# A two-graph transformer kernel: four groups in flight, dense units dealt to attention steps, and probabilities scaled on GpSimd

## The chip, the core and the metric

One core of one Trainium2 chip runs the program. The metric is device time in microseconds. TensorE is PE, VectorE DVE, ScalarE ACT, GpSimd POOL, and SyncE, which issues the DMAs, SP. All five take their instructions in the order written and meet through semaphores.

## The reference

32 graphs of S = 256 nodes and H = 256 features pass one transformer layer with 8 heads of 32 and an adjacency mask:

```
nx = layernorm(x, ln1)
q, k, v = nx @ Wq + bq, nx @ Wk + bk, nx @ Wv + bv
attn = softmax(where(adj, q k^T / sqrt(32), -1e9))
x = x + (attn @ v) @ Wo + bo
out = x + gelu(layernorm(x, ln2) @ W1 + b1) @ W2 + b2      # 256 -> 1024 -> 256
```

## The kernel before

Two graphs form a group (512 tokens), 16 groups in all. Every dense product is made of three products of fp32r halves: hi x hi, hi x lo, lo x hi, where lo is the value less its rounded hi. The loop body of iteration j works on three groups at once: attention, Wo, LN2 and W1 of group j-1, LN1, QK and V of group j, and W2 of group j-2. Iterations 0 to 17; the first and last ones leave out what has no group.

Attention has 16 steps, one head of one graph each. In a step PE makes two score products (`scores`, L376), DVE adds the mask and takes the row maximum into probs (`maxima`, L743), ACT takes the exponential and sums the rows (`exps`, L586), PE transposes the 256x256 block in four pieces (`turn`, L392), and ACT or DVE copies it out of its bank (`copy_turned`, L596, L753). Four steps form a quad, whose heads PE multiplies with V (`values`, L408). The row sums are used after that: DVE inverts those of a quad (L760) and widens them (`invert`, L764), PE transposes them (`turn_inverse`, L419, the units RT0 to RT3), ACT copies them (L602), and DVE multiplies the quad's output by them (`normalise`, L774). ACT and DVE or POOL split the result into attn_hi and attn_lo (L609, L781, L940).

Dense units each fill one of three PSUM banks (`DENSE_BANK`, L40): two Wo and V units of 12 products of 128x256, four QK (two m of q and k for each half of the heads) and eight W1 units of 6 products of 128x512 (L360, L504), transposes of both norms (L447, L457), and W2 as 32 pieces of 3 products (L435). The pieces of W2 stand between the steps of attention by the table `MLP_UNITS` (L52); QK, V, Wo and the LN2 transposes follow the steps, then W1 with four steps' scores of the next group between. In the W1 stretch ACT makes the gelu into a ring of two buffers (L647), DVE rounds it to hid_hi (L827) and makes half of hid_lo (L830), POOL the other half (L990).

POOL also seeds `result` with x_mid + b2 (L948), adds bo to x_mid (L965), normalises LN1 (L958), widens the mask (L974) and takes the inverse deviations (L932, L935). DVE adds Wo's output to x_mid and takes its statistics (`add_attention`, L812 to L717). SP issues, in this order in the loop: x_mid's load (L309), the mask's (L313), two stores of the result (L318), norm1's load (L323), and 32 small copies that stack q and k for the score products (`fill_stack`, L286).

A wait count is held in program order: an instruction that waits holds everything behind it on its engine.

## Time and profile before

| | |
|---|---|
| median of 3 runs | 929.67 us (928.73 to 929.78) |
| span of the profiled execution | 929.1 us |
| PE busy | 863.2 us, 93% of the span |
| DVE busy | 733.1 us, 79% |
| ACT busy | 594.6 us, 64% |
| POOL busy | 333.1 us, 36% |
| granted TensorE clock, mean | 0.989 |

The profile and the times of the runs come from separate executions; the span reaches from the first to the last instruction of the profiled one, which is told by its span alone. Busy means that an instruction of the engine is under way; idle time in front of an instruction is put down to what released it.

### The profile page before, as it was taken

How to read it: one execution, taken by the hardware profiler on the slowest of the kernel's cores; microseconds unless marked ns; L12 is line 12 of the kernel's file. 1: busy time of each engine (PE TensorE's matmuls, PEld its weight loads, DVE VectorE, ACT ScalarE, POOL GpSimd, SP SyncE). 2: the span in 40 equal slices, each digit the busy share in tenths (PEclk: the TensorE clock that was granted, in tenths of full speed). 3: DMA queues.
4: the chain of work that ended last, by engine and by line, in shares of the span. 5: the costliest groups of instructions: out<-in, count | busy, mean ns of one | idle time of the engine just before them, and what ended most of it. 6: DMA issues, size and time to landing. Idle time of an engine off the chain costs nothing.

```text
span 929.1 us, 22034 instructions
## 1 busy us (share of the span) xinstructions
PE 863.2 (93%) x6460; PEld 750.8 (81%) x6460; DVE 733.1 (79%) x2105; ACT 594.6 (64%) x1602; POOL 333.1 (36%) x309
## 2 busy tenths in 40 slices
PE   4679999999999999999999999999999999999978
PEld 4558888888888878888887888888888888888857
DVE  3577978888797888879788887888888797887854
ACT  1385767668576765857677585767748576675832
POOL 1422617144161613426152342615225161432312
PEclk9899999999999999999999999999999999999979
DMA  6636345271734518163361816337081542707100
GB/s 198 150 84 145 78 118 127 58 171 40 174 80 104 139 45 181 40 161 93 92 151 35 191 40 148 94 89 165 21 197 47 135 108 76 175 16 175 54 12 23
DMA packets 77873, 98.24 MB, mean 106 GB/s; under 512 B 17936, under 2 KB 44816, under 8 KB 77840
## 3 DMA queue, kind: packets, MB, share of 16 engines
q1 hardware_dynamic: 77840, 97.83, 42.8%
q8 instruction: 17, 0.28, 0.1%
q14 instruction: 16, 0.13, 0.0%
HBM read 22.29 MB, written 8.39 MB: 33 GB/s over the span
## 4 chain that ended last, share of the span: by engine, by line
PE 85%; DVE 8%; issue 3%; SPq 2%; DMA 1%; ACT 1%; DVEq 0%; POOL 0%; POOLq 0%; ACTq 0%
PE dense L504 19%; PE dense L360 19%; PE dense L435 17%; PE pt_bank L392 10%; PE pv_bank L408 7%; PE score_bank L376 7%; DVE inv_wide L764 4%; SPq L286 2%; DVE probs L743 2%; PE dense L419 2%; PE dense L447 2%; PE dense L457 1%; DVE probs_t L753 1%; DMA probs<-in_wq 1%; PE pv_bank L347 0%
## 5 line engine op out<-in xcount | busy, mean ns | idle before, releaser
L586 ACT ACTIVATE probs<-probs,neg_max 128x256 f32<-128x256 f32 x512 | 254.2, 500 | 5.3 <-DVE neg_max L743 5.1
L743 DVE CUSTOM_DVE_ANT_0 probs<-score_bank,mask_add 128x256 f32<-128x256 f32 x512 | 192.7, 418 | 49.1 <-PE pt_bank L392 43.8
L435 PE MATMUL dense<-w_hi,hid_hi 128*128 128x256 f32 x512 | 162.5, 317 | 0.0
L392 PE MATMUL pt_bank<-ident,probs 128*128 128x128 f32 x1024 | 155.2, 274 | 1.1 <-DVE probs_t L753 1.1
L435 PE MATMUL dense<-w_hi,hid_lo 128*128 128x256 f32 x512 | 144.5, 282 | 0.0
L435 PE MATMUL dense<-w_lo,hid_hi 128*128 128x256 f32 x512 | 144.4, 282 | 0.0
L647 ACT ACTIVATE hidden<-dense,b_col 128x512 f32<-128x512 f32 x128 | 88.3, 690 | 86.3 <-PE dense L504 55.7
L990 POOL TENSOR_TENSOR hid_lo<-hidden,hid_hi 128x512 fp32r<-128x512 f32 x64 | 82.5, 1289 | 166.0 <-DVE hid_hi L827 166.0
L376 PE MATMUL score_bank<-stack 128*128 128x256 f32 x512 | 107.3, 297 | 22.8 <-DVE neg_max L743 14.3
L392 PEld LDWEIGHTS pt_bank<-ident,probs 128*128 128x128 f32 x1024 | 118.0, 141 | 10.5 <-issue 5.3
L376 PEld LDWEIGHTS score_bank<-stack 128*128 128x128 f32 x512 | 80.9, 191 | 44.5 <-DVE neg_max L743 21.6
L827 DVE CAST hid_hi<-hidden 128x512 fp32r<-128x512 f32 x128 | 85.3, 667 | 28.5 <-ACT hidden L647 27.3
L504 PE MATMUL dense<-attn_hi,w_hi 128*128 128x512 f32 x256 | 102.8, 402 | 0.7 <-ACT attn_hi L621 0.7
L504 PE MATMUL dense<-attn_hi,w_lo 128*128 128x512 f32 x256 | 101.1, 395 | 0.0
L596 ACT COPY probs_t<-pt_bank 128x512 f32<-128x512 f32 x128 | 74.3, 580 | 41.8 <-PE pt_bank L392 41.8
L435 PEld LDWEIGHTS dense<-w_lo,hid_hi 128*128 128x128 f32 x512 | 97.8, 191 | 0.6
L435 PEld LDWEIGHTS dense<-w_hi,hid_hi 128*128 128x128 f32 x512 | 97.3, 190 | 0.6
L435 PEld LDWEIGHTS dense<-w_hi,hid_lo 128*128 128x128 f32 x512 | 97.0, 190 | 0.0
L586 ACT ACTIVATION_READ_ACCUMULATOR probs<-probs,neg_max 128x1 f32 x512 | 97.0, 190 | 0.0
L940 POOL TENSOR_TENSOR attn_lo<-attn,attn_hi 128x256 fp32r<-128x256 f32 x32 | 23.6, 737 | 187.1 <-ACT attn_hi L609 187.1
L753 DVE COPY probs_t<-pt_bank 128x512 f32<-128x512 f32 x128 | 87.6, 684 | 3.7 <-PE pt_bank L392 3.4
L932 POOL TENSOR_SCALAR var<-moments 128x2 f32<-128x2 f32 (+1 forms) x48 | 13.9, 289 | 188.9 <-DVE moments L717 183.0
(98 smaller groups left out, 1920.5 us busy)
## 6 DMA issues: line engine op xcount, KB each, us to landing
stack<-proj SPq DMA_DIRECT2D x512, 128.0 KB, 2.4
norm<-in_x SPq DMA_DIRECT2D x16, 512.0 KB, 3.7
x_mid<-in_x SPq DMA_DIRECT2D x16, 512.0 KB, 3.7
out<-result SPq DMA_DIRECT2D x32, 256.0 KB, 2.2
probs_t<-in_w SPq DMA_DIRECT2D x2, 1024.0 KB, 9.7
adj_u<-in_adj SPq DMA_DIRECT2D x16, 128.0 KB, 3.5
probs<-in_wq SPq DMA_DIRECT2D x1, 256.0 KB, 6.0
probs<-in_wk SPq DMA_DIRECT2D x1, 256.0 KB, 6.2
```

The source lines that it names most:

```text
L360: last = pe.matmul(bank, lhs(a, c), rhs(b, c), start=(c == 0 and n == 0), stop=(c == KC - 1 and n == 2))
L376: last = pe.matmul(score_bank[t % 2][:, S * q:S * q + S], stack[:, 0, h, S * b + P * q:S * b + P * q + P], stack[:, 1, h, S * b:S * b + S] ...
L392: last = pe.transpose(pt_bank[t % 2][:, S * k + P * q:S * k + P * q + P], probs[:, t % 4, q, P * k:P * k + P], ident[:])
L435: last = pe.matmul(bank_of(unit)[:, H * u:H * u + H], hid[a][:, piece, P * tile:P * tile + P], split["w2"][b][:, piece, :], start=(piece = ...
L504: last = pe.matmul(bank_of(unit)[:], w[a][:, k, P * f:P * f + P], ln2[b][:, k, :], start=(n == 0), stop=(n == 3 * KC - 1))
L586: nc.scalar.activation(probs[:, t % 4, q, :], probs[:, t % 4, q, :], ACT.Exp, bias=neg_max[:, t, q:q + 1], scale=-1.0, accum_out=row_sum[: ...
L596: nc.scalar.copy(probs_t[:, t % 8, :], pt_bank[t % 2][:]).then_inc(pt_by_act, 1)
L647: nc.scalar.activation(hidden[:, f % 2, :], bank_of(unit)[:], ACT.Gelu, bias=b1_col[:, f:f + 1], scale=1.0).then_inc(read[plan.bank(unit)], 1)
L743: nc.vector.tensor_tensor_reduce(probs[:, t % 4, q, :], score_bank[t % 2][:, S * q:S * q + S], mask_add[:, QT * b + q, :], -SCALE, HUGE, A ...
L753: nc.vector.tensor_copy(probs_t[:, t % 8, :], pt_bank[t % 2][:]).then_inc(pt_by_dve, 1)
L827: nc.vector.tensor_copy(hid_hi[:, f, :], hidden[:, f % 2, :]).then_inc(hid_hi_ready, 1)
L990: nc.gpsimd.tensor_tensor(hid_lo[:, f, :], hidden[:, f % 2, :], hid_hi[:, f, :].bitcast(F32), ALU.subtract).then_inc(hid_lo_by_pool, 1)
```

## The change

The body of iteration j now works on four groups: LN1 and QK of group j, attention and V of group j-1, Wo, LN2 and W1 of group j-2, W2 of group j-3. Iterations run from 0 to 18. The dense units stand in the steps: Wo in steps 0 and 1, V in 2 and 3, the LN2 transposes in 5 and 6, the LN1 transposes in 7 and 8, QK in 9, 10, 14 and 15, W2's pieces in 4 to 8 and 11 to 13. After the steps come the eight W1 units, with the last two transposes, the last quad and the next group's first scores between them. The order of heads changes: heads 0 to 3 of both graphs, then 4 to 7.

The row sums are inverted per step on DVE (`invert`), and POOL multiplies each probs block by them (`scale_probs`), two instructions per step, before PE transposes it. The units RT0 to RT3, inv_wide, inv_t and attn go. ACT and DVE split the quad's output straight from its bank. x_mid, result, their loads, stores and adds are split in halves of one graph. DVE copies 6 of 16 transposed blocks where it copied 8, and makes hid_lo for 3 of 8 units where it made 4; the gelu ring has three buffers, two of which hold norm2 in between.

```diff
-DENSE_BANK = {
-    "W2_0": 1, "W2_1": 2, "RT0": 0, "LN1T0": 1, "RT1": 0, "LN1T1": 1, "RT2": 0, "QK0": 1, "QK1": 2, "RT3": 0,
-    "Wo0": 1, "QK2": 0, "Wo1": 2, "V0": 1, "V1": 2, "LN2T0": 1, "LN2T1": 2, "QK3": 0,
-    "W1_0": 1, "W1_1": 2, "W1_2": 0, "W1_3": 1, "W1_4": 2, "W1_5": 0, "W1_6": 2, "W1_7": 0,
...
+DENSE = {
+    "Wo0": (0, 2), "Wo1": (1, 2), "V0": (2, 1), "V1": (0, 1), "W2_0": (1, 3), "LN2T0": (2, 2), "LN2T1": (0, 2),
+    "LN1T0": (2, 0), "LN1T1": (0, 0), "QK0": (2, 0), "QK1": (0, 0), "W2_1": (1, 3), "QK2": (2, 0), "QK3": (0, 0),
+    "W1_0": (1, 2), "W1_1": (2, 2), "W1_2": (0, 2), "W1_3": (1, 2), "W1_4": (2, 2), "W1_5": (0, 2), "W1_6": (1, 2),
+    "W1_7": (2, 2),
 }
...
-COPIED_BY_ACT = (0, 2, 5, 7, 9, 11, 13, 15)
+COPIED_BY_DVE = (3, 4, 6, 8, 11, 13)
-MLP_UNITS = (4, 4, 2, 2, 2, 2, 2, 1, 2, 2, 2, 1, 2, 1, 2, 1)
+MLP_PIECES = (0, 0, 0, 0, 4, 3, 3, 3, 3, 0, 0, 5, 5, 6, 0, 0)
+HIDDEN_RING = 3
+HID_LO_BY_DVE = (1, 4, 7)
...
+            def load_x_mid(j, b):
+                wait(sp, norm2_ready, TILES * (j - 2) + QT * (b + 1))
+                carried(sp)
+                wait(sp, result_seeded[b], j - 1)
+                carried(sp)
+                sp.dma_start(x_mid[:, QT * b:QT * b + QT], x_dram[:, bass.ds((j - 1) * TILES + QT * b, QT)]
+                             ).then_inc(x_mid_in[b], 16)
...
+                if plan.has(j, 3):
+                    store(j, 0)
...
-                    wait(sp, scores_ready, STEPS * j)
+                    fill_stack(j, 0)
+                if plan.has(j, 1):
+                    load_x_mid(j, 0)
+                if plan.has(j, 3):
+                    store(j, 1)
+                if plan.has(j, 1):
+                    load_x_mid(j, 1)
+                if plan.has(j, 0):
+                    fill_stack(j, 1)
+                if plan.has(j, -1):
+                    wait(sp, mask_ready, j + 1)
                     carried(sp)
...
-            def turn_inverse(j, quad):
-                unit = f"RT{quad}"
-                wait(pe, wide_ready, QUADS * (j - 1) + quad + 1)
-                wait_free(pe, j, unit)
-                for q in range(QT):
-                    last = pe.transpose(bank_of(unit)[:, P * q:P * q + P],
-                                        inv_wide[:, q].rearrange("p g d -> p (g d)"), ident[:])
-                last.then_inc(filled[plan.bank(unit)], 1)
...
+            def dense_first(j, t):
+                if plan.has(j, 2) and t in (0, 1):
+                    project_out(j, t)
+                if plan.has(j, 1) and t in (2, 3):
+                    project_v(j, t - 2)
+                if plan.has(j, 2) and t in (5, 6):
+                    turn_norm2(j, t - 5)
+                if plan.has(j, 0) and t in (7, 8):
+                    turn_norm1(j, t - 7)
+                if plan.has(j, 0) and t in (9, 10):
+                    project(j, t - 9)
+            def dense_second(j, t, pieces):
+                if plan.has(j, 3):
+                    for n in range(pieces, pieces + MLP_PIECES[t]):
+                        mlp_out(j, n)
+                if plan.has(j, 0) and t in (14, 15):
+                    project(j, t - 12)
...
+                    if attends and t + 1 < STEPS:
+                        scores(j - 1, t + 1)
...
+                    dense_first(j, t)
...
+                    if attends and t >= 2:
+                        turn(j, t - 2)
+                    dense_second(j, t, sum(MLP_PIECES[:t]))
+                    if attends and t in (6, 10, 14):
+                        values(j, (t - 6) // 4)
...
+                    if attends and f == 0:
+                        turn(j, 14)
+                    if attends and f == 2:
+                        turn(j, 15)
+                    if attends and f == 4:
+                        values(j, 3)
+                    if now and f == 6:
+                        scores(j, 0)
...
-            def copy_inverse(j, quad):
-                unit = f"RT{quad}"
-                wait_filled(act, j, unit)
-                wait(act, attn_ready, QUADS * (j - 1) + quad - 1)
-                nc.scalar.copy(inv_t[:, quad % 2, :], bank_of(unit)[:, 0:S]).then_inc(read[plan.bank(unit)], 1)
...
+            def invert(j, t):
+                wait(dve, exps_ready, 2 * (STEPS * (j - 1) + t + 1))
+                nc.vector.reciprocal(row_inv[:, t, :], row_sum[:, t, :]).then_inc(inv_ready, 1)
...
-            def invert(j, quad):
-                a = j - 1
-                wait(dve, wide_ready, QUADS * a + quad)
-                wait(dve, probs_ready, 2 * (STEPS * a + 4 * quad + 4))
-                nc.vector.reciprocal(row_inv[:], row_sum[:, 4 * quad:4 * quad + 4, :]).then_inc(inv_ready, 1)
-                if quad > 0:
-                    wait_filled(dve, j, f"RT{quad - 1}")
-                wait(dve, inv_ready, QUADS * a + quad + 1)
...
-            def normalise(j, quad):
-                wait(dve, pv_done, QUADS * (j - 1) + quad + 1)
-                wait_read(dve, j, f"RT{quad}")
-                wait(dve, attn_hi_ready, QUADS * (j - 1) + quad - 1)
-                if quad in (2, 3):
-                    wait(dve, attn_lo_by_pool, KC * (j - 1) + quad - 1)
-                nc.vector.tensor_tensor(attn[:, quad % 2, :], pv_bank[:, S * (quad % 2):S * (quad % 2) + S],
-                                        inv_t[:, quad % 2, :], ALU.mult).then_inc(attn_ready, 1)
...
+                    if attends and t >= 1:
+                        invert(j, t - 1)
+                    if attends and t + 1 < STEPS:
+                        maxima(j - 1, t + 1)
+                    if before and t in (1, 2):
+                        add_attention(j, t - 1)
+                    if before and t in (3, 4):
+                        ln2_normalise(j, t - 3)
+                    if before and t in (6, 7):
+                        split_norm2(j, t - 6)
+                    if attends and t in (8, 12):
+                        split_attn(j, (t - 8) // 4)
+                    if now and t in (8, 9):
+                        split_norm1(j, t - 8)
+                    if last and t == 9:
                         add_mlp(j, 0)
+                    if now and t in (10, 11):
+                        split_proj(j, t - 10)
+                    if plan.has(j, -1) and t in (12, 13):
+                        ln1_statistics(j + 1, 2 * (t - 12))
+                        ln1_statistics(j + 1, 2 * (t - 12) + 1)
+                    if last and t == 14:
+                        add_mlp(j, 1)
+                    if now and t == 15:
+                        split_proj(j, 2)
+                    if attends and t >= 2:
+                        copy_turned(j, t - 2)
...
+            def scale_probs(j, t):
+                wait(pool, inv_ready, STEPS * (j - 1) + t + 1)
+                carried(pool)
+                for q in range(QT):
+                    last = nc.gpsimd.tensor_scalar(probs[:, t % 4, q, :], probs[:, t % 4, q, :],
+                                                   row_inv[:, t, q:q + 1], 1.0, ALU.mult, ALU.mult)
+                last.then_inc(probs_ready, 1)
+            def bias_x_mid(group, b):
+                wait(pool, x_mid_in[b], 16 * (group + 1))
+                tiles = x_mid[:, QT * b:QT * b + QT, :]
+                nc.gpsimd.tensor_tensor(tiles, tiles, bo_all[:].unsqueeze(1).broadcast_to([P, QT, H]),
+                                        ALU.add).then_inc(x_biased[b], 1)
...
+                    if attends and t >= 1:
+                        scale_probs(j, t - 1)
+                    if before and t == 0:
+                        bias_x_mid(j - 2, 1)
+                    if now and t in (0, 1, 4, 5) and not (isinstance(j, int) and j == 0):
+                        ln1_normalise(j, (0, 1, 4, 5).index(t))
+                    if before and t in (2, 3):
+                        ln2_deviation(j, t - 2)
+                    if before and t == 11:
+                        seed_result(j, 0)
+                    if attends and t == 14:
+                        if isinstance(j, int) and j == 1:
+                            pool.wait_ge(biases_ready, 3)
+                        bias_x_mid(j - 1, 0)
+                if attends:
+                    scale_probs(j, 15)
```

How instructions move, at three places. Names of units in the waits: filled and read count the uses of a dense bank.

DVE at the end of W1 and of the iteration. Before (L827, L830 round a gelu, L743 is a step's maximum):

```order
L830 TENSOR_TENSOR hid_lo<-hidden,hid_hi 128x512 [waits hid_hi_ready]
L827 CAST hid_hi<-hidden 128x512 [waits read2]
L743 ISA probs,neg_max<-score_bank,mask_add 128x256 [waits scores_ready,pt_filled]
L743 ISA neg_max 128x1
L743 ISA probs,neg_max<-score_bank,mask_add 128x256
L743 ISA neg_max 128x1
L827 CAST hid_hi<-hidden 128x512 [waits read0]
L830 TENSOR_TENSOR hid_lo<-hidden,hid_hi 128x512 [waits hid_hi_ready]
```

and of the change (L752, L755 and L678 are the same three):

```order
L752 CAST hid_hi<-hidden 128x512 [waits read1]
L752 CAST hid_hi<-hidden 128x512 [waits read2]
L755 TENSOR_TENSOR hid_lo<-hidden,hid_hi 128x512 [waits hid_hi_ready]
L678 ISA probs,neg_max<-score_bank,mask_add 128x256 [waits pt_filled,mask_ready,scores_ready]
L678 ISA neg_max 128x1
L678 ISA probs,neg_max<-score_bank,mask_add 128x256
L678 ISA neg_max 128x1
```

The maxima of the next group's first steps stood before and between the rounding; the first of them now stands behind all of it, and the others in the next iteration's steps.

DVE in steps 8 and 9 of the change (L704 makes a norm1_lo, which frees the LN1 bank for QK0; before, these stood in steps 11 and 14 and QK0 behind step 15):

```order
L704 TENSOR_TENSOR norm_lo<-dense,norm_hi 128x512 [waits norm1_hi_ready]
L692 COPY probs_t<-pt_bank 128x512 [waits pv_done,pt_filled]
L684 RECIPROCAL row_inv<-row_sum 128x2 [waits exps_ready]
L678 ISA probs,neg_max<-score_bank,mask_add 128x256 [waits scores_ready,pt_filled]
L678 ISA neg_max 128x1
L678 ISA probs,neg_max<-score_bank,mask_add 128x256
L678 ISA neg_max 128x1
L704 TENSOR_TENSOR norm_lo<-dense,norm_hi 128x512 [waits norm1_hi_ready]
```

The second norm1_lo stands behind the reciprocal and the maxima of its step.

SP in the loop, before:

```order
L309 DMA x_mid<-in_x 128x4x256
L313 ISA [waits mask_ready]
L313 DMA adj_u<-in_adj 128x4x256
...
L323 DMA norm<-in_x 128x4x256
...
L286 DMA stack<-proj 32x2x512 [waits read2]
L286 DMA stack<-proj 32x2x512 x15
```

and of the change, where L285 loads half of x_mid:

```order
L298 DMA stack<-proj 32x2x512 [waits read0]
L298 DMA stack<-proj 32x2x512 x15
L79 ISA
L285 ISA [waits norm2_ready,result_seeded0]
L285 DMA x_mid<-in_x 128x2x256
```

The first half of x_mid is now loaded behind 16 of the stack's copies of the same iteration; POOL adds bo to it (L877, step 14) ahead of its scalings of steps 14 and 15.

## Rows read from the trace of the kernel before

**Rows 1.** The page: busy time, share of the span and instructions of each engine.

```profile
PE 863.2 (93%) x6460; PEld 750.8 (81%) x6460; DVE 733.1 (79%) x2105; ACT 594.6 (64%) x1602; POOL 333.1 (36%) x309
```

**Rows 2.** POOL's x_mid add, 100 to 800 us: ns min/median/max, first and last start.

```profile
L965 POOL TENSOR_TENSOR x_mid<-x_mid,bo_all x13: 2358/2364/2370, 105.7 to 761.8; 128x1024 f32<-128x1024 f32 x13
```

**Rows 3.** Waits of PE in one period, 433.8 to 488.5 us: total, times, longest.

```profile
PE score_bank L376 <- DVE neg_max L743: 0.9, 1, 0.9
```

**Rows 4.** Timeline of PE around two transposes of the inverse (start, duration, idle before).

```profile
436.31 0.44 PE L419 MATMUL dense<-ident,inv_wide 128*128 128x128 f32 x2 [1.25 <-DVE inv_wide L764]
...
443.49 0.38 PE L419 MATMUL dense<-ident,inv_wide 128*128 128x128 f32 x2
443.80 1.07 PE L408 MATMUL pv_bank<-probs_t,v_nat 128*32 128x256 f32 x16
```

**Rows 5.** Timeline of PE: a step's transposes, a QK unit, half a group of Wo.

```profile
438.45 0.60 PE L392 MATMUL pt_bank<-ident,probs 128*128 128x128 f32 x4
...
439.01 0.29 PE L435 MATMUL dense<-w_lo,hid_hi 128*128 128x256 f32 x1
...
457.59 0.40 PE L360 MATMUL dense<-norm_hi,wq_hi 128*128 128x512 f32 x1
...
458.98 0.28 PE L360 MATMUL dense<-wo_hi,attn_hi 128*128 128x256 f32 x1
...
460.41 0.28 PE L360 MATMUL dense<-wv_hi,norm_hi 128*128 128x256 f32 x1
```

**Rows 6.** Timelines at the end of W1: PE's next unit, DVE's last rounding, POOL's seeding.

```profile
477.55 0.28 PE L435 MATMUL dense<-w_hi,hid_hi 128*128 128x256 f32 x1
478.47 0.88 DVE L827 CAST hid_hi<-hidden 128x512 fp32r<-128x512 f32 x1
479.39 2.78 DVE L830 TENSOR_TENSOR hid_lo<-hidden,hid_hi 128x512 fp32r<-128x512 f32 x1
482.10 0.41 DVE L743 CUSTOM_DVE_ANT_0 probs<-score_bank,mask_add 128x256 f32<-128x256 f32 x1
482.79 0.42 DVE L743 CUSTOM_DVE_ANT_0 probs<-score_bank,mask_add 128x256 f32<-128x256 f32 x1
479.03 2.59 POOL L948 TENSOR_TENSOR result<-x_mid,b_all 128x1024 f32<-128x1024 f32 x1
```

**Rows 7.** Timeline of DVE: one residual add, first and last piece.

```profile
457.84 0.68 DVE L812 TENSOR_TENSOR x_mid<-dense,x_mid 128x512 f32<-128x512 f32 x1
...
459.23 0.41 DVE L717 BATCH_NORM_AGGREGATE moments<-stats 128x2 f32<-128x6 f32 x2
```

**Rows 8.** Groups of POOL by line and shape: count, busy us, mean ns, idle before.

```profile
L958 POOL TENSOR_SCALAR norm<-norm,moments,rstd 128x256 f32<-128x256 f32 x60 | 72.7, 1223 | 3.3 <-POOL rstd L935 3.3
...
L974 POOL TENSOR_SCALAR mask_add<-adj_u 128x1024 f32<-128x1024 uint8 x16 | 16.7, 1045 | 10.7 <-DMA adj_u<-in_adj 9.3
...
L932 POOL TENSOR_SCALAR var<-moments 128x2 f32<-128x2 f32 x32 | 6.1, 192 | 180.7 <-DVE moments L717 180.7
```

**Rows 9.** SP's queue in one period, and DMA issues of the page (us to landing).

```profile
456.73 20.84 SPq L286 DMA_DIRECT2D stack<-proj  x32
...
x_mid<-in_x SPq DMA_DIRECT2D x16, 512.0 KB, 3.7
out<-result SPq DMA_DIRECT2D x32, 256.0 KB, 2.2
```

**Rows 10.** Timelines: first scores; last gelu of iterations 1, 15 and 16.

```profile
37.35 1.42 PE L376 MATMUL score_bank<-stack 128*128 128x256 f32 x4
...
95.08 0.69 ACT L647 ACTIVATE hidden<-dense,b_col 128x512 f32<-128x512 f32 x1 [0.58 <-PE dense L504]
...
860.39 0.69 ACT L647 ACTIVATE hidden<-dense,b_col 128x512 f32<-128x512 f32 x1 [0.92 <-PE dense L504]
...
914.22 0.69 ACT L647 ACTIVATE hidden<-dense,b_col 128x512 f32<-128x512 f32 x1 [0.67 <-PE dense L504]
```

**Rows 11.** Groups of DVE: the reciprocal of a quad's row sums.

```profile
L760 DVE RECIPROCAL row_inv<-row_sum 128x8 f32<-128x8 f32 x64 | 12.7, 198 | 5.3 <-ACT probs L586 5.3
```

More of the change, by code:

```diff
@@ L506, in mlp_in @@
[L506 removed]
+                three(bank_of(unit)[:], lambda a, k: w[a][:, k, P * f:P * f + P], lambda b, k: ln2[b][:, k, :],
+                      filled[plan.bank(unit)])
+            def dense_first(j, t):
[9 more added lines that the diff above has]
+                    project(j, t - 9)
@@ L643, in gelu @@
                 wait_filled(act, j, unit)
-                lo_ready, count = hid_lo_count(j - 1, f)
-                wait(act, lo_ready, count - 1)
-                nc.scalar.activation(hidden[:, f % 2, :], bank_of(unit)[:], ACT.Gelu, bias=b1_col[:, f:f + 1],
-                                     scale=1.0).then_inc(read[plan.bank(unit)], 1)
+                if f >= HIDDEN_RING:
+                    wait_hid_lo(act, j - 2, f - HIDDEN_RING)
+                nc.scalar.activation(hidden[:, f % HIDDEN_RING, :], bank_of(unit)[:], ACT.Gelu,
+                                     bias=b1_col[:, f:f + 1], scale=1.0).then_inc(read[plan.bank(unit)], 1)
             def body(j):
-                now, before = plan.has(j, 0), plan.has(j, 1)
+                now, attends, before = plan.has(j, 0), plan.has(j, 1), plan.has(j, 2)
                 if isinstance(j, int) and j == 0:
@@ L833, in body @@
+                if f in HID_LO_BY_DVE:
+                    wait(dve, hid_hi_ready, FC * (j - 2) + f + 1)
+                    nc.vector.tensor_tensor(hid_lo[:, f, :], hidden[:, f % HIDDEN_RING, :],
+                                            hid_hi[:, f, :].bitcast(F32), ALU.subtract).then_inc(hid_lo_by_dve, 1)
             def body(j):
-                now, before, two_before = (plan.has(j, back) for back in (0, 1, 2))
+                now, attends, before, last = (plan.has(j, back) for back in (0, 1, 2, 3))
```

472 lines of the change are left out of this document (179 added, 293 removed).

## The prediction

> **What bounds the kernel now.** I read the page first: PE is busy 93% of the span, DVE 79%, POOL 36% [rows 1]. An average does not say what a stage waits for, so next comes the period. GpSimd's add to x_mid comes once a group, and its 13 starts between 105.7 and 761.8 us lie 54.7 us apart [rows 2]. In one such period PE is idle in two places: 0.9 us before a score product, for a row maximum on DVE [rows 3], and 1.25 us before the first transpose of the inverted row sums, for DVE [rows 4]. So PE's stream takes 54.7 - 2.2 = 52.5 us, and only work taken from that stream or a removed wait can gain; every new PE wait costs in full, about 13 times over.
>
> **What is removed.** PE loses 8 transposes of the inverse per group. Three of the four pairs take 0.31 us, start to start; the fourth takes 0.44 us [rows 4]: 1.4 us. The stream becomes 51.1 us. The two waits of before, 2.2 us, go in their old form; what is late next follows below. DVE loses the widening copy, the scaling of the heads' output and two of its eight bank copies, and gains a reciprocal per step, at most 0.20 us each (the 128x8 form) [rows 11]; ACT swaps one small copy for another. Neither is near its limit, so I price their totals at nothing, and only their place in a chain counts. PE at 51.1 us covers them.
>
> **What a scaling on GpSimd costs.** No row shows it. Below: GpSimd's TENSOR_SCALAR with constants takes 192 ns for 2 columns and 1045 ns for 1024 [rows 8], a slope of 0.83 ns, so 0.40 us for 256 columns. Above: the normalisation of the same 128x256 f32 shape takes 1.22 us [rows 8]. It has two operands per partition and a subtraction; the new one has one such operand, a constant and only multiplications. The rows do not say which of these makes it slow. I take 0.40 us, because the constant and the multiply are those of the fast row, and keep 1.22 us as a rival; this is the weakest choice here. Then POOL has 333.1/16 = 20.8 us per group [rows 1] plus 32 x 0.40 = 13 us: 34 us of 51, no bound.
>
> The Trainium skill, "GPSIMD Engine Reference", section "Engine selection", calls one-input work on GpSimd roughly line rate, but lists elementwise work under VectorE. The fast row agrees with line rate, the 1.22 us row does not. By its figures (128 lanes at 1.2 GHz, section "Specifications") one scaling would be an estimated 0.21 us, and the sum about 10 us less than mine.
>
> **Three waits that the new order makes.** Pieces of PE work, start to start: 12 products of a Wo or V unit 1.43 us, 6 of a QK or W1 unit 1.39 us, one step's four transposes 0.44 us (438.45 to 439.01, less the product between) [rows 5]; a product of the 12 takes 0.12, so a score pair 0.24 and a piece of W2 0.36.
>
> (a) From the last W1 unit into attention. Call its end T. Before, four steps' scores and maxima were done by then; now only scores(0), and maxima(0) stands behind the last rounding on DVE. In the trace the last cast ends at T+1.8 (477.55 to 479.35), and DVE's hid_lo of that unit, alone about 0.69 us, takes 2.78 us, ending when GpSimd's 2.59 us add ends [rows 6]. Now GpSimd has the x_mid add of half the size there, so I take 1.5 us: T+3.3. A step's maxima take 0.69 us (482.10 to 482.79) [rows 6]: T+4.0. PE, after scores(1) and Wo0, wants scores(2) at T+1.7: 2.3 us idle. DVE goes on with maxima(1), reciprocal, maxima(2), the residual add with its statistics (1.7 us [rows 7]), reciprocal, maxima(3), the second add, reciprocal(2): T+10.1. Scaling both halves takes 0.8 us and a handover 0.1, so transposes(2) start at T+11.1. PE's work to there is 7.8 us. Together 3.3 us idle; 2.4 if hid_lo runs alone.
>
> (b) QK0 in step 9 waits for the second norm1_lo, which DVE makes in its step 9, behind maxima(10), which waits for scores(10), issued just ahead of QK0. Scores 0.24, handover 0.2, maxima 0.7, the 128x512 subtraction 0.7 (as the DVE add of rows 7): 1.6 us idle.
>
> (c) In step 14 GpSimd adds bo to half of x_mid, ahead of scale(14). That half's DMA stands in SP's queue behind 16 stack copies, which wait for QK1 to be read. Call QK1's end E. Transposes and PV 1.45, ACT's attn_hi and proj to E+2.7, DVE's proj to E+3.4. The 32 stack copies take 20.84 us to issue [rows 9], so 16 take 10.4: E+13.9. The DMA of 256 KB takes between the 2.2 us of a 256 KB store and the 3.7 us of a 512 KB load [rows 9]; I take 2.9: E+17.0. The add, half of 2.36 us [rows 2], 1.3 with its start; scale(14) 0.9: transposes(14) at E+19.3. PE gets there at E+15.6: 1.45, steps 11 to 15 with 16 pieces of W2, two QK units and one quad's values (1.07 us [rows 4]) 12.8, W1_0 1.4. 3.7 us idle (3.0 to 4.5). Behind that wait on POOL stand scale(15), the mask, LN1's deviation and hid_lo(0); behind turn(14) on ACT the gelus, which then just keep up.
>
> The period is 51.1 + 3.3 + 1.6 + 3.7 = 59.7 us, against 54.7.
>
> **Filling and draining.** Before: scores(0) at 37.4 us, last gelu of the first and of the last full iteration at 95.1 and 860.4 us, 914.2 us in the one after [rows 10], end 929.1. After: a first attention alone (T at about 82: start 37, 3.5 for the stack halves, ten steps at the 1.5 us that ACT's exps and copy set, 4 of extra dense work, wait (b), then 19.3 from E and 2 to its end), a second with W1 but no W2 (54), 13 full periods (776), one without QK and LN1 (59.7 - 5.6 - 0.9 - 5.3 = 48), one with Wo, W2, W1 alone (2.9 + 11.4 + 0.9 + 11.1 + 3 of LN2 chain = 29), and the last W2 as before (15). Sum 1004; the span of the profiled execution is 929.1 us, the median of the runs 929.67, so 0.6 on top: 1005 us. The fourth stage costs one partly filled iteration more, which this includes.
>
> **Rivals.** GpSimd is the bound: if a scaling costs 1.22 us, POOL has 20.8 + 39.1 = 59.9 us of work per group, and it stands still at T until the first reciprocal (1 us) and at the x_mid DMA (2.5 us): 63 us. 13 x 63 = 819, with T of the first iteration at 95, then 63, 60, 30 and 15: 1083 us. For: the same shape's row. Against: it is dearer than a two-input operation per column and has operands that this one lacks.
>
> PE's stream is the bound, faster: if DVE, SP and GpSimd run ahead enough that (a) to (c) shrink to 1.5 us in all, the period is 52.6 us: 13 x 52.6 = 684, with 76, 46, 46, 28 and 15 around it: 895 us. For: the old row shows PE 96% full, and each wait hangs on one place in a queue. Against: the order puts each late item directly behind what it waits for. It decides below a period of about 54.5 us, that is 3.4 us of waits.
>
> The work only moves: the transposes go, the chain at T comes, and (c) is hidden because SP's copies issue faster or the load lands early. Period 51.1 + 3.3 + 1.6 = 56, total 955. For: (c) is my longest chain. Against: 0.65 us per copy is a row, and nothing stands between the copies.
>
> **How the numbers follow.** My forecast, waits (a) to (c) with a cheap scaling, has chance 0.47; GpSimd as bound 0.25; (c) hidden 0.10; PE's stream 0.18. The likeliest gives 1005 us, by its own bounds 980 to 1030. To leave out no more than 2 in 10 the range goes from 955, the case of (c) hidden, to 1090, just over GpSimd as bound. A measurement of this kernel tells 0.2% (2 us) from no change. Faster 0.17, within 0.2% 0.02, slower 0.81.
>
> **What would show it.** A mean of L870 near 400 ns, not 1220. PE idle before scores for DVE's maxima near 2.3 us a period, before QK0 for norm_lo 1.6 us, before transposes(14) 3.7 us, with GpSimd waiting for the x_mid DMA at the same time; the period from L877's starts near 60 us; PE's share down to some 85%. PE idle under 3.4 us per period in sum, or no wait of GpSimd for x_mid, would make it wrong.

## The result and the profile after

The changed kernel takes 1075.39 us, median of 4 runs (1074.54 to 1076.91), against 929.22 us before: the ratio is 1.157, with a 95% interval of 1.155 to 1.159. Slower was right and the range of 955 to 1090 us holds the time, but the forecast of 1005 us was 70 us too low. The bounds of its own case, 980 to 1030 us, do not hold the time: the range does because its upper end was set by the rival in which GpSimd is the bound (1083 us), and the profile shows that this is not what happened. That the range holds the time is luck.

The page of the changed kernel, busy times and GpSimd's scaling (L870):

```profile
PE 903.0 (84%) x6332; PEld 770.9 (72%) x6332; DVE 666.3 (62%) x2153; ACT 585.1 (55%) x1568; POOL 579.7 (54%) x837
L870 POOL TENSOR_SCALAR probs<-probs,row_inv 128x256 f32<-128x256 f32 x512 | 240.8, 484 | 250.1 <-DVE row_inv L684 248.4
```

A scaling takes 484 ns, near the 0.40 us taken and far from 1.22 us, and GpSimd waits 248 us for reciprocals: it has time to spare. PE is busy for 40 us more than before [rows 1] although it makes 128 products fewer. That is the first sign of something that the sum lacks: the same products take longer.

**The period.** Twelve of them, between GpSimd's add to the first half of x_mid at 129.93 and at 893.70 us: PE's waits, then the row of the windows (length, busy time of PE, PEld, DVE, ACT, POOL with counts, granted clock, DMA share, GB/s). The last row is one period of the kernel before.

```profile
PE pt_bank L380 <- POOL probs L870: 55.2, 19, 5.3
PE score_bank L365 <- DVE neg_max L678: 28.2, 12, 2.6
PE dense L348 <- DVE norm_lo L704: 21.1, 12, 1.8
129.93:893.70 763.77, 660.85 (x4704) 565.05 (x4704) 492.70 (x1596) 438.46 (x1176) 433.96 (x624) 0.94 0.38 93
...
433.81:488.50 54.69, 52.49 (x402) 45.83 (x402) 45.37 (x132) 36.99 (x102) 20.75 (x20) 1.00 0.44 108
```

The period is 763.77/12 = 63.65 us: PE is idle for 102.9/12 = 8.6 us and busy for 55.1. The prediction had 59.7: 8.6 of waits and 51.1 of stream. The sum of the waits is as forecast to a tenth, in the three places that it named; all that is missing lies in the busy time, and the last column but two says why: the granted clock is 0.94, where in the period of before it was 1.00, as it was in all twelve from 105.7 to 761.8 us.

**Wait (c)**, step 14. Timelines of SP, GpSimd and PE in one period:

```profile
371.61 10.24 SPq L298 DMA_DIRECT2D stack<-proj  x16
382.30 0.40 SPq L285 DMA_DIRECT2D x_mid<-in_x  x1
385.23 1.26 POOL L877 TENSOR_TENSOR x_mid<-x_mid,bo_all 128x512 f32<-128x512 f32 x1 [6.66 <-DMA x_mid<-in_x]
386.47 1.84 POOL L870 TENSOR_SCALAR probs<-probs,row_inv 128x256 f32<-128x256 f32 x4
387.53 0.87 PE L380 MATMUL pt_bank<-ident,probs 128*128 128x128 f32 x4 [3.72 <-POOL probs L870]
```

It reads as the prediction had it: 16 copies of the stack take 10.2 us to issue, then comes the half of x_mid (2.9 us), then the add, then the scaling, and PE has been waiting 3.7 us by then. One reads it from the last row up: from PE's wait to GpSimd, from there to the DMA, and from the DMA to what stands ahead of it in SP's queue.

**Waits (a) and (b)**, at the end of W1 and in step 9. Timelines of DVE, GpSimd and PE:

```profile
402.63 1.45 POOL L877 TENSOR_TENSOR x_mid<-x_mid,bo_all 128x512 f32<-128x512 f32 x1
402.99 1.63 DVE L755 TENSOR_TENSOR hid_lo<-hidden,hid_hi 128x512 fp32r<-128x512 f32 x1
404.55 0.41 DVE L678 CUSTOM_DVE_ANT_0 probs<-score_bank,mask_add 128x256 f32<-128x256 f32 x1
405.37 0.50 PE L365 MATMUL score_bank<-stack 128*128 128x256 f32 x2 [2.30 <-DVE neg_max L678]
...
425.92 0.42 DVE L678 CUSTOM_DVE_ANT_0 probs<-score_bank,mask_add 128x256 f32<-128x256 f32 x1
426.26 0.68 DVE L704 TENSOR_TENSOR norm_lo<-dense,norm_hi 128x512 fp32r<-128x512 f32 x1
427.00 0.50 PE L348 MATMUL dense<-norm_hi,wq_hi 128*128 128x512 f32 x1 [1.75 <-DVE norm_lo L704]
```

2.3 us ahead of a score product (2.3 forecast) and 1.75 ahead of QK0 (1.6 forecast). The second part of (a), 1.0 us ahead of transposes(2), is 1.3 us in seven of the twelve periods and none in the other five: those in which the clock falls behind the first part, as the next paragraphs show, so that PE arrives late by itself.

**The clock.** Windows of 1.5 us around the end of wait (c) in the period before that, and two W1 products of the same shape, one in the half-clock stretch and one behind it:

```profile
321.50:323.00 1.50, 0.00 (x0) 0.00 (x0) 0.00 (x0) 0.00 (x0) 1.50 (x4) 0.99 0.00 0
323.00:324.50 1.50, 1.40 (x6) 1.31 (x7) 0.00 (x0) 0.26 (x1) 1.42 (x3) 0.50 0.00 0
324.50:326.00 1.50, 1.50 (x5) 1.21 (x4) 0.00 (x0) 1.48 (x2) 1.33 (x3) 0.50 0.00 0
326.00:327.50 1.50, 1.50 (x7) 1.17 (x7) 0.48 (x2) 1.40 (x3) 0.54 (x2) 0.88 0.00 0
327.50:329.00 1.50, 1.50 (x10) 1.26 (x9) 1.47 (x2) 0.90 (x2) 1.16 (x1) 1.00 0.00 0
```

```profile
389.48 0.63 PE L348 MATMUL dense<-norm_hi,w_hi 128*128 128x512 f32 x1
391.68 0.40 PE L348 MATMUL dense<-norm_hi,w_hi 128*128 128x512 f32 x1
```

PE stood idle until 323.1 us; then its clock is granted at half, 1.2 instead of 2.4 GHz, for some 3.4 us, and the products take 0.63 us instead of 0.40. Counted at half the speed, such a fall costs (0.01 + 0.50 + 0.50 + 0.12) x 1.5 = 1.7 us. Over the twelve periods there are 21 of them, four of which last twice as long: one at wait (c) in every period, five behind the first part of (a) (2.3 us), four behind (b) (1.75 us). The four long ones begin about 1 us before wait (c) ends, and what lies in idle time costs nothing. Counted in windows of 0.1 us, and only as far as PE was busy, 3.3 us a period are lost; the periods of before lose none. So 63.65 = 8.6 of waits + 3.3 of clock + 51.7 of stream. The Trainium skill, "TensorE: Matmul & The Clock Gate", section "HAM oscillation — how this bites in real kernels", tells of a kernel in which every wait for a DMA drops PE to its lower clock, so that the next batch starts there. The rows agree for wait (c), in twelve periods of twelve; behind (a) and (b), 2.3 and 1.75 us long, it happens in five and four of twelve.

**Filling and draining.** The gelus of iteration 2 and of iterations 14 and 15 (count, ns min/median/max, first and last start):

```profile
L597 ACT ACTIVATE hidden<-dense,b_col x8: 683/689/692, 135.2 to 145.9; 128x512 f32<-128x512 f32 x8
...
L597 ACT ACTIVATE hidden<-dense,b_col x16: 687/690/693, 898.7 to 974.5; 128x512 f32<-128x512 f32 x16
```

Iteration 2 ends at 145.9 us, forecast 82 + 54 = 136; the 13 full periods take 828.6 us, forecast 776; from there to the end it is 98.2 us, forecast 92. The 69 us between the span of 1072.7 us and 1004 are thus 10 at the start, 53 in the periods and 6 at the end.

### The profile page after: what moved, and what is told of

Read it like the earlier page. It is cut to its first block, busy times and chain, and to the rows that moved or that the text cites. A ratio compares the mean times of both kernels' runs of the same rounds, so it can differ in the third digit from the quotient of the medians.

```text
span 1072.7 us, 22623 instructions
## 1 busy us (share of the span) xinstructions
PE 903.0 (84%) x6332; PEld 770.9 (72%) x6332; DVE 666.3 (62%) x2153; ACT 585.1 (55%) x1568; POOL 579.7 (54%) x837
## 4 chain that ended last, share of the span: by engine, by line
PE 60%; issue 19%; DVE 11%; POOL 3%; SPq 2%; ACT 2%; DMA 1%; DVEq 1%; POOLq 0%; ACTq 0%
PE dense L348 26%; PE dense L412 13%; PE pt_bank L380 8%; PE score_bank L365 5%; PE pv_bank L397 5%; DVE probs L678 3%; POOL probs L870 3%; SPq L298 2%; DVE norm_lo L704 2%; DVE hid_hi L752 1%; PE dense L432 1%; DVE x_mid L728 1%; ACT hidden L597 1%; PE dense L423 1%; DVE probs_t L692 1%
## 5 line engine op out<-in xcount | busy, mean ns | idle before, releaser
L870 POOL TENSOR_SCALAR probs<-probs,row_inv 128x256 f32<-128x256 f32 x512 | 240.8, 484 | 250.1 <-DVE row_inv L684 248.4
L678 DVE CUSTOM_DVE_ANT_0 probs<-score_bank,mask_add 128x256 f32<-128x256 f32 x512 | 194.8, 419 | 130.6 <-PE score_bank L365 122.9
L380 PE MATMUL pt_bank<-ident,probs 128*128 128x128 f32 x1024 | 166.5, 288 | 80.7 <-POOL probs L870 80.7
L552 ACT COPY probs_t<-pt_bank 128x512 f32<-128x512 f32 x160 | 93.9, 587 | 233.9 <-PE pt_bank L380 233.7
L752 DVE CAST hid_hi<-hidden 128x512 fp32r<-128x512 f32 x128 | 91.4, 716 | 161.7 <-ACT hidden L597 161.1
L412 PE MATMUL dense<-w_hi,hid_hi 128*128 128x256 f32 x512 | 154.1, 301 | 4.2 <-DVE x_mid L728 2.5
L365 PE MATMUL score_bank<-stack 128*128 128x256 f32 x512 | 117.1, 313 | 36.4 <-DVE neg_max L678 32.9
L923 POOL TENSOR_TENSOR hid_lo<-hidden,hid_hi 128x512 fp32r<-128x512 f32 x80 | 103.8, 1299 | 75.9 <-DVE hid_hi L752 75.9
L348 PE MATMUL dense<-norm_hi,w_hi 128*128 128x512 f32 x256 | 115.6, 452 | 0.9 <-DVE result L748 0.9
L348 PE MATMUL dense<-norm_lo,w_hi 128*128 128x512 f32 x256 | 110.2, 430 | 0.0
L348 PE MATMUL dense<-norm_hi,w_lo 128*128 128x512 f32 x256 | 108.8, 425 | 0.0
L877 POOL TENSOR_TENSOR x_mid<-x_mid,bo_all 128x512 f32<-128x512 f32 x32 | 43.4, 1357 | 105.5 <-DMA x_mid<-in_x 105.5
```

What stands on the lines that cost most here:

```text
L348: last = pe.matmul(bank, lhs(a, c), rhs(b, c), start=(c == 0 and n == 0), stop=(c == KC - 1 and n == 2))
L365: last = pe.matmul(score_bank[t % 2][:, S * q:S * q + S], stack[:, 0, h, S * b + P * q:S * b + P * q + P], stack[:, 1, h, S * b:S * b + S] ...
L380: last = pe.transpose(pt_bank[t % 2][:, S * k + P * q:S * k + P * q + P], probs[:, t % 4, q, P * k:P * k + P], ident[:])
L412: last = pe.matmul(bank_of(unit)[:, H * u:H * u + H], hid[a][:, piece, P * tile:P * tile + P], split["w2"][b][:, piece, :], start=(piece = ...
L552: nc.scalar.copy(probs_t[:, t % 8, :], pt_bank[t % 2][:]).then_inc(pt_by_act, 1)
L678: nc.vector.tensor_tensor_reduce(probs[:, t % 4, q, :], score_bank[t % 2][:, S * q:S * q + S], mask_add[:, QT * b + q, :], -SCALE, HUGE, A ...
```

## Experiments

Two things had to be shown: that the three waits have the causes given, and that the fall of the clock follows from waits and not from the new mix of work. All comparisons are with 929.4 to 929.6 us for the kernel before. The first four runs were made together.

**1. The load of x_mid ahead of the stack copies.** SP, in the loop:

```diff
-                if plan.has(j, 0):
-                    fill_stack(j, 0)
                 if plan.has(j, 1):
                     load_x_mid(j, 0)
+                if plan.has(j, 0):
+                    fill_stack(j, 0)
```

> SP issues the first half of x_mid's load ahead of the 16 stack copies of step 10, nothing else changes. Theory: PE's 3.7 us wait ahead of transposes(14) is the x_mid chain, and PE's clock fell to half for 3.4 us (1.7 us lost) at or just after it in 4 of the 6 falls that three periods of the changed kernel hold. Then the period falls from 63.7 by 3.7 and by some 2.3 of clock to about 57.7 us, POOL's wait for the x_mid DMA goes, and the run takes about 985 us (980 to 1000). Rival A: the lower clock has nothing to do with the waits (it is set by how much the other engines do): only the wait is won, 3.7 x 14 and 6 in the first iteration, 1017 us with the granted clock still at 0.94. Rival B: what stands behind it on GpSimd or ScalarE is as late, so less than 2 us per period are won: over 1040 us.

988.45 us (988.06 to 988.91), ratio to before 1.063 (1.061 to 1.065). The theory holds, both rivals fall. PE's waits between 150 and 850 us are now

```profile
PE score_bank L365 <- DVE neg_max L678: 24.4, 12, 2.1
PE dense L348 <- DVE norm_lo L704: 21.1, 12, 1.8
PE pt_bank L380 <- POOL probs L870: 5.3, 4, 1.4
```

Transposes(14) wait no more. The period falls by 5.7 us: 4.4 of waits and 1.2 of clock (2.2 us are still lost, by falls that now begin at waits (a) and (b)). These falls show what one costs. A period of this run takes 58.6 us when the clock falls behind (b), and also when it falls behind (a) and (b); it takes 57.0 us when it falls behind (a) alone. So one behind (b) costs 1.6 us, while one behind (a) costs nothing more: the 1.3 us wait ahead of transposes(2), which is there in four periods, is there only where no fall followed (a). This one place in SP's queue was worth 87 us.

**2. Norm1_lo ahead of the maxima.** ScalarE (first) and DVE:

```diff
+                    if now and t == 9:
+                        split_norm1(j, 1)
                     if attends:
                         exps(j, t)
...
+                    if now and t == 8:
+                        split_norm1(j, 0)
+                        split_norm1(j, 1)
                     if attends and t in (8, 12):
                         split_attn(j, (t - 8) // 4)
-                    if now and t in (8, 9):
-                        split_norm1(j, t - 8)
```

> ScalarE rounds the second half of norm1 ahead of the exponentials of step 9, and DVE makes both norm1_lo in step 8, ahead of attn_lo: the second no longer stands behind maxima(10). Theory: PE's wait of 1.75 us ahead of QK0 shrinks to 0.1 to 0.5, nothing takes its place, and one clock fall in three periods goes too: 1.4 to 2.2 us per period, 1045 us (1040 to 1057). Rival: the exponentials of step 9 and maxima(10), each 0.6 to 1.1 us later, make a wait for scores or transposes of steps 9 to 12 of the same size: 1070 to 1077 us.

1041.6 us (1037.0 to 1043.5), ratio 1.121 (1.119 to 1.123). That is within the theory's range. The wait ahead of QK0 is gone and nothing took its place: 2.6 us per period, of which 1.7 are waits and 0.9 clock.

**3. Maxima(0) ahead of the last rounding.** DVE, end of W1:

```diff
                 for f in range(FC):
+                    if now and f == 7:
+                        maxima(j, 0)
                     if before:
                         round_hidden(j, f)
...
-                if now:
-                    maxima(j, 0)
```

> DVE takes maxima(0) of the next group ahead of the last rounding (hid_hi and hid_lo of W1_7) instead of behind it. Theory: the wait of 2.35 us ahead of scores(2) goes, and with it one clock fall in three periods; the wait of 1.33 us ahead of transposes(2) stays or shrinks, since maxima(1) still stands behind hid_lo: 2.4 to 4.2 us per period, 1030 us (1015 to 1042). Rival: the wait only moves, because the slow hid_lo (1.65 us, beside GpSimd's add) still holds maxima(1) and the DVE chain to the scaling of step 2: under 1 us per period, over 1060 us.

1058.56 us (1057.5 to 1062.6), ratio 1.140 (1.137 to 1.143): between the two. The wait did move: ahead of a score product there are 0.9 us a period instead of 2.35, but ahead of transposes 5.5 instead of 4.6. In all PE is idle 8.1 us a period instead of 8.6, so the rival was right on the wait; the rest of the gain, 0.8 us, is that 2.4 us of clock are lost instead of 3.3.

**4. All three.**

> The three edits together. Theory: of 63.7 us per period some 7 to 9 us of waits and 3.4 us of clock go, since no wait of over 1.5 us is left to set off a fall: 51.5 to 54 us, granted clock 0.98 or more, and 1075 - 14 x 11 - 8 = 913 us (895 to 935), at or below the kernel before. Rival A: the lower clock stays near 0.94 without the waits: 960 us or more. Rival B: with PE ahead the next engine is the bound (GpSimd has 36 us of work per period, DVE 41, ACT 37, SP 21 in one piece): new waits of 3 us or more per period, 950 us or more.

949.67 us (946.7 to 951.5), ratio 1.022 (1.020 to 1.025). Three periods of this run and their waits:

```profile
442.09:608.46 166.37, 156.47 (x1177) 134.12 (x1176) 127.64 (x402) 109.53 (x296) 111.57 (x158) 1.00 0.43 106
PE pt_bank L380 <- POOL probs L873: 5.4, 3, 1.8
PE score_bank L365 <- DVE neg_max L680: 4.3, 3, 1.4
```

The clock is back at 1.00 with the same 392 products a period, the same scalings and more work per microsecond on every engine. So the falls did not come from the mix of work, and Rival A is out. The time still misses the theory's range by 15 us and ends 0.3 us short of Rival B's, whose price is thus nearly met: 3.2 us of waits are left, and the period is 55.5 us, not below 54. They are no new ones, though, but the chain of (a), DVE's maxima and GpSimd's scaling, as the next two runs show.

**5 and 6. The chain to transposes(2), on DVE and on GpSimd.** DVE in run 5; GpSimd in run 6, on top of it:

```diff
-                    if attends and t >= 1:
+                    if attends and t >= 1 and t not in (2, 3):
                         invert(j, t - 1)
                     if attends and t + 1 < STEPS:
                         maxima(j - 1, t + 1)
+                    if attends and t in (1, 2):
+                        invert(j, t)
...
+                    if last and t == 3:
+                        make_hid_lo(j - 3, FC - 1)
...
-                    if now and t in (0, 1, 4, 5) and not (isinstance(j, int) and j == 0):
-                        ln1_normalise(j, (0, 1, 4, 5).index(t))
+                    if now and t in (4, 5) and not (isinstance(j, int) and j == 0):
+                        ln1_normalise(j, t - 2)
...
+                if plan.has(j, -1):
+                    ln1_deviation(j + 1)
+                    ln1_normalise(j + 1, 0)
                 if attends:
                     scale_probs(j, 15)
...
-                    ln1_deviation(j + 1)
+                    ln1_normalise(j + 1, 1)
```

> On top of the three edits: DVE makes hid_lo of W1_7 in step 3 of the next iteration instead of at the end of W1, and takes the reciprocals of steps 1 and 2 ahead of the residual adds instead of behind them. Of the 55.45 us per period of the run with all three edits 3.2 us are two PE waits, 1.42 ahead of a score product for DVE's maxima(1), 1.81 ahead of transposes(2) for scale(2). Theory: both are DVE's chain (hid_lo of 1.66 us, add and statistics of 1.8 us ahead of reciprocal(2)), so both go but for 0.3 to 0.8 us: period 52.5 to 53.0, about 913 us (905 to 920), below the kernel before. Rival: GpSimd's queue holds scale(2) as much (x_mid add, two LN1 normalisations, the LN2 deviation stand ahead of it), so 1 to 1.5 us of the second wait stay: 922 to 932 us.

> As the run before, and GpSimd takes LN1's deviation and two of the four LN1 normalisations (1.6 and 1.2 us each) out of steps 0 and 1: the deviation and one stand ahead of scale(15) of the iteration before, where GpSimd waited 3.8 us, the other behind the mask. Theory of DVE's chain: nothing more is won, within 3 us of the run before. Rival, GpSimd's queue: 0.5 to 1.5 us per period more, 8 to 20 us. Either way, if PE then waits under 0.5 us per period, the period is the stream of 52.2 us and the run takes 905 us.

935.9 us (932.5 to 937.4), ratio 1.008 (1.005 to 1.011), and 924.57 us (921.8 to 928.0), ratio 0.994 (0.992 to 0.997). The fifth run missed both expectations on the high side: it won 14 us, the wait for the maxima went whole, but 2.2 us a period stayed ahead of transposes. The sixth won 11 us more, so GpSimd's queue held the scaling as much as DVE's chain did. It is the first version below the kernel before, by 0.6%. The 905 us that were expected if PE waited under 0.5 us a period are not tested by it: PE still waits 1.6 us. PE's waits and the windows row of the sixth, 150 to 850 us:

```profile
PE pt_bank L380 <- POOL probs L882: 21.2, 26, 1.2
150.00:850.00 700.00, 677.61 (x5103) 580.69 (x5102) 539.14 (x1724) 474.24 (x1279) 472.06 (x672) 1.00 0.44 109
```

**7. The inverse transposes alone**, in the kernel before:

```diff
-                for q in range(QT):
-                    last = pe.transpose(bank_of(unit)[:, P * q:P * q + P],
-                                        inv_wide[:, q].rearrange("p g d -> p (g d)"), ident[:])
-                last.then_inc(filled[plan.bank(unit)], 1)
+                pe.sem_inc(filled[plan.bank(unit)], 1)
```

> The kernel before with the 8 transposes of the inverse per group left out on PE; PE keeps the wait ahead of them and signals ScalarE itself (ScalarE copies what the bank holds, so the heads are scaled by the wrong numbers). The prediction priced them at 1.4 us per group, but the changed kernel's PE stream, at full clock, is 52.0 to 52.2 us against 52.5 before, 0.3 to 0.5 us less. Theory: the price was right and the new interleaving costs about 1 us elsewhere: 929 - 16 x 1.4 = 907 us (903 to 911). Rival: the price was wrong, because the products around them then stand as far apart: 929 - 16 x 0.4 = 923 us (919 to 927).

926.04 us (923.6 to 928.5), ratio 0.997 (0.995 to 0.998). By the total the rival is right; the trace says otherwise. PE's waits, then DVE, ScalarE and PE at one of them, and last DVE and PE at the same place in the kernel before:

```profile
PE pv_bank L408 <- ACT inv_t L599: 21.9, 12, 1.8
PE score_bank L376 <- DVE neg_max L740: 12.1, 13, 0.9
...
322.16 2.21 DVE L761 COPY inv_wide<-row_inv 128x256 f32<-128x256 f32 x1
324.59 0.37 ACT L599 COPY inv_t<-dense 128x256 f32<-128x256 f32 x1 [1.11 <-PEq L418]
325.05 1.07 PE L408 MATMUL pv_bank<-probs_t,v_nat 128*32 128x256 f32 x16 [1.83 <-ACT inv_t L599]
...
434.00 2.18 DVE L764 COPY inv_wide<-row_inv 128x256 f32<-128x256 f32 x1
436.76 1.07 PE L408 MATMUL pv_bank<-probs_t,v_nat 128*32 128x256 f32 x16
```

PE's stream fell from 52.5 to 51.4 us a period, 1.1 of the 1.4. But the wait that was 1.25 us ahead of the first transposes [rows 4] is now 1.8 ahead of the products with V. The profile puts it down to ScalarE's copy of the inverse, yet no instruction of PE waits for that copy; what PE waits for is DVE's widening, which ends at 324.37 us, and then it gives the signal that this edit put in the transposes' place. The products start 0.68 us behind the widening, 0.58 in the kernel before with the two transposes between (436.18 to 436.76), so this pair gave nothing back, and whether the new signal holds PE was not told apart. In two of the 13 periods between 150 and 850 us the clock falls behind this wait, too.

**8. A dearer scaling.** GpSimd, in the changed kernel:

```diff
                     last = nc.gpsimd.tensor_scalar(probs[:, t % 4, q, :], probs[:, t % 4, q, :],
-                                                   row_inv[:, t, q:q + 1], 1.0, ALU.mult, ALU.mult)
+                                                   zero_col[:, 0:1], row_inv[:, t, q:q + 1],
+                                                   ALU.subtract, ALU.mult)
```

> The changed kernel with GpSimd's scaling written as (probs - 0) * inverse with a column of zeros: two operands per partition and a subtraction, as in LN1's normalisation of the same shape, which takes 1.22 us; the result is the same. Theory: two such operands are what makes that row slow, so a scaling takes 1.2 us instead of 0.48 and GpSimd's work rises from 36 to 60 us per period. Then the x_mid chain and the chain to transposes(2) grow by 1.5 us each and GpSimd stands still at both: period 68 to 72 us, about 1150 us (1120 to 1190). Rival A: the number of such operands does not matter and a scaling stays near 0.48 us: 1075 us. Rival B: 1.2 us, but hidden in GpSimd's idle time of 27 us per period: under 1100 us.

1192.63 us (1190.4 to 1196.3), ratio 1.283 (1.279 to 1.287), just over the upper end.

```profile
L872 POOL TENSOR_SCALAR probs<-probs,zero_col,row_inv 128x256 f32<-128x256 f32 x512 | 619.5, 1221 | 55.2 <-DVE row_inv L685 55.1
```

1221 ns: this form is what made the row of the normalisation slow [rows 8]. Whether the second operand or the subtraction does it was not told apart. The period is 70.5 us, of which 12.5 are waits and 5.2 lost clock. The weakest choice of the prediction, between 0.40 and 1.22 us, was thus worth 117 us, and its rival's 1083 us were too few.

**9. LN2's deviations a step later**, on top of run 6. GpSimd (first) and DVE:

```diff
-                    if before and t in (2, 3):
-                        ln2_deviation(j, t - 2)
+                    if before and t in (3, 4):
+                        ln2_deviation(j, t - 3)
...
-                    if attends and t >= 1 and t not in (2, 3):
+                    if attends and t >= 1 and t not in (2, 3, 4):
...
-                    if attends and t in (1, 2):
+                    if attends and t in (1, 2, 3):
...
-                    if before and t in (3, 4):
-                        ln2_normalise(j, t - 3)
+                    if before and t in (4, 5):
+                        ln2_normalise(j, t - 4)
```

> On top of the run with all edits so far (period 53.84 us, PE waits 0.5 ahead of transposes(3) and 1.15 ahead of transposes(5) for GpSimd's scaling): GpSimd takes LN2's two inverse deviations in steps 3 and 4 behind the scaling of the step instead of 2 and 3, DVE the two normalisations in 4 and 5, and reciprocal(3) stands behind maxima(4) in step 3. Theory: scale(2) and the next ones stand behind deviations that wait for DVE's residual adds, so both PE waits go but for 0.3 us: period 52.5, 924.6 - 14 x 1.3 = 906 us (902 to 913). Rival: the LN2 transposes of steps 5 and 6, a step closer to their input, take the wait over: 918 us or more.

932.53 us (929.4 to 936.7), ratio 1.004 (1.003 to 1.006), in the rival's range. The waits for the scaling go, and the LN2 transposes (L432) take them over:

```profile
PE dense L432 <- DVE hidden L744: 14.7, 25, 0.8
PE pt_bank L380 <- POOL probs L882: 4.5, 13, 0.4
```

That is not all of it. PE's idle time is 1.6 us a period, no more than in run 6, while its busy time at full clock rose from 52.1 to 52.7 us; it is this that makes the run 8 us longer, and its cause is open.

**10. One wait put back**: run 6 with SP's order of the changed kernel (experiment 1 undone).

> The run with all edits so far (no clock fall between 150 and 850 us, period 53.84) with one edit taken back: x_mid's first half is loaded behind the 16 stack copies again, as in the changed kernel. Theory, a long PE wait sets off the clock fall: one wait of 3.7 us per period comes back and with it a fall of 1.7 us in at least two periods of three, so the period rises by 4.8 to 5.4 us and the run takes about 998 us (988 to 1008), granted clock 0.95 to 0.975. Rival: the falls of the changed kernel came from its other waits or its order, so the clock stays at 1.00 in the periods and only 3.7 us come back: 976 to 984 us.

1017.92 us (1016.3 to 1018.8), ratio 1.096 (1.093 to 1.098): above the theory's range, far from the rival's. PE behind the wait, and the windows row of two periods in a row:

```profile
489.06 1.11 PE L380 MATMUL pt_bank<-ident,probs 128*128 128x128 f32 x4 [3.72 <-POOL probs L882]
...
491.25 0.63 PE L348 MATMUL dense<-norm_hi,w_hi 128*128 128x512 f32 x1
...
492.48 0.40 PE L348 MATMUL dense<-norm_hi,w_hi 128*128 128x512 f32 x1
```

```profile
485.91:545.05 59.14, 53.64 (x392) 45.80 (x392) 40.62 (x133) 36.52 (x98) 36.62 (x52) 0.97 0.40 100
545.05:606.00 60.95, 54.61 (x392) 46.47 (x392) 41.16 (x135) 36.72 (x98) 36.06 (x52) 0.94 0.40 100
```

The place of one load in SP's queue adds 93 us. Each period has a fall of the clock at the wait of 3.7 us. In every second period it begins where the wait ends; in the others it begins about 1 us earlier, while PE still stands idle, and lasts twice as long. From one end of the wait to the next the periods take 59.2 and 60.3 us in turn, so the long ones cost 1.1 us more. This is the test that settles the cause: one load's place in SP's queue brings back the long wait, and with it the falls, which run 6 does not have between 150 and 850 us.

What PE does in one period, in us, from 12 whole periods (11 in runs 4 to 6, 9 and 10). The clock lost is counted from windows of 0.1 us, as far as PE was busy in them and as if half clock were half speed; the stream is what is left of the busy time:

| | period | idle | lost to the clock | stream |
|---|---|---|---|---|
| before | 54.7 | 2.2 | 0 | 52.5 |
| changed | 63.65 | 8.6 | 3.3 | 51.7 |
| 1 load first | 58.0 | 4.2 | 2.2 | 51.6 |
| 2 norm1_lo first | 61.1 | 6.9 | 2.4 | 51.8 |
| 3 maxima first | 62.3 | 8.1 | 2.4 | 51.9 |
| 4 all three | 55.5 | 3.3 | 0 | 52.2 |
| 5 DVE's chain | 54.7 | 2.4 | 0 | 52.3 |
| 6 and GpSimd's | 53.8 | 1.7 | 0 | 52.1 |
| 7 before, no RT | 54.4 | 2.8 | 0.3 | 51.4 |
| 8 dearer scaling | 70.5 | 12.5 | 5.2 | 52.9 |
| 9 deviations later | 54.3 | 1.6 | 0 | 52.7 |
| 10 wait put back | 59.8 | 5.6 | 2.3 | 51.9 |

## Why the prediction missed by 70 us

**Right.** The direction; the scaling's price near its lower bound; the three waits, each at its place and size (2.3, 1.75 and 3.7 us against 2.3, 1.6 and 3.7), with the causes that runs 1 to 3 confirm. The second part of (a) was there in some periods only. Idle time per period, 8.6 us, is what the sum says.

**The step that failed** is "every new PE wait costs in full": it costs more than that. The sum puts 8.6 us of waits on a stream of 51.1 us at full clock, while the new waits, of 1.75 to 3.7 us where before none was over 1.3, also halve PE's clock, wait (c) in every period and the others in some: 3.3 us a period, some 43 of the 53 us missing in the 13 periods. Wait (c) alone was priced at 3.7 us; taking it away gave 5.7, putting it back into a version without falls cost 6.0. The trace of before held the warning, outside of its periods: between 37 and 100 us, where its first scores wait, the mean granted clock is 0.93.

**Mis-sized.** PE's stream is 51.7 us, not 51.1, which is 8 us in all: by run 7 the transposes of the inverse are worth 1.1 us, not 1.4, and the rest is not explained. Three readings are off by 0.1 to 0.6 us without weight in the result. The residual add with its statistics takes 1.8 us by rows 7, not 1.7; DVE's hid_lo of before ends at 482.17 us and GpSimd's add at 481.62 [rows 6], not together; and E+13.9 and 2.9 make E+16.8, not E+17.0. The first two iterations took 10 us more than priced and the end 6 more; they were not taken apart, and how much of it is clock stays open.

**The rivals.** GpSimd as the bound would have meant 1.2 us a scaling; run 8 makes that kernel, and it takes 1193 us. That (c) is hidden needed SP's copies to issue faster or the load to land early; neither happened. The stream as the bound needed waits of under 3.4 us a period; runs 4 to 6 reach them by moving instructions on SP, ACT, DVE and POOL, so the idea of the change can work. What it gives is small: run 6 has a period of 53.8 us against 54.7, and of the 12 us that this saves some 7 go to the additional, partly filled iteration and the rest of the filling. Its forecast of 895 us took the stream at 51.1 us with 1.5 of waits; the stream is 52.1.

**Open.** The stream of the same 392 products is 51.6 us in one run and 52.9 in another. Part of that is the way of counting: W1 products start 0.43 us apart at half clock and 0.24 at full, less than twice as far, so by an estimate from these two figures the stream of the changed kernel and of runs 1 to 3 and 10 is 0.2 to 0.3 us too small in the table; that brings them near the 52.1 of run 6. Why runs 8 and 9 stand higher no run tells. What decides whether the clock falls behind a shorter wait is open as well, and it is not the length alone: behind the same 1.75 us of (b) it fell in 4 periods of 12 in the changed kernel and in 7 of 12 in run 1, behind 1.8 us in none of 11 in run 4.

## What to carry over

A wait of PE is priced by its length and by what the clock loses behind it. In this kernel two waits of 1.4 and 1.8 us a period cost their length alone in run 4, one of 1.75 us was followed by a fall in a third of the periods where longer waits stood beside it, and one of 3.7 us cost 6 in all; look at the granted clock of windows behind the longest waits, in the filling and draining of the old kernel if its steady part has none. When an order is rewritten, follow every new wait into the queue of the engine that ends it, SP's above all: here one load behind 16 small copies cost 87 of 146 us. And before work is taken off PE, see whether it stands beside a wait: in run 7 one pair of transposes of four did, and gave nothing back.

## What was not expected of the hardware

DVE's hid_lo takes 0.69 us where GpSimd is idle beside it (at 393.17 us) and 1.63 us where GpSimd's add runs (at 402.99). With one of a group's three moved to step 3, as in run 5, their mean falls:

```profile
L757 DVE TENSOR_TENSOR hid_lo<-hidden,hid_hi 128x512 fp32r<-128x512 f32 x48 | 64.3, 1341 | 1.6
```

```profile
L756 DVE TENSOR_TENSOR hid_lo<-hidden,hid_hi 128x512 fp32r<-128x512 f32 x48 | 49.7, 1034 | 1.1
```

(run 4, then run 6). The Trainium skill, "SBUF — State Buffer", section "SBUF: two separate sides", says that a DVE instruction with two inputs in SBUF shares a pair of ports with GpSimd, and that whichever starts first holds it for its whole length while the other is blocked. The durations agree. And GpSimd's TENSOR_SCALAR of one shape took 484 ns with one operand per partition, a constant and two multiplications, and 1221 ns with two such operands and a subtraction.
